# The scan's carried state turned on ScalarE, with a buffer of its own for the turned-back result

### Which function is being tuned?

```python
def sconv(x, phazor_c, last_conv_c):
    r = jnp.abs(phazor_c)
    p = jnp.tanh(r) * jnp.exp(1j * jnp.angle(phazor_c))
    prog = p[None, :] ** jnp.arange(L, dtype=jnp.float32)[:, None]
    ...   # causal convolution of x with prog, by FFT
    conv = conv + last_conv_c[None, None, :] * prog[None] * p[None, None, :]
    return conv.real.astype(x.dtype)

# attention part, x is 2 x 2048 x 1024; DIM 128, DFF 512, 4 layers
h = einsum('blv,dv->bld', layernorm(x), Win) + bin
for each layer:
    y = sconv(silu(layernorm(h, l1w, l1b)), pr + 1j * pi, lr + 1j * li)
    h = h + y * scl
    y = layernorm(h, l2w, l2b)
    h = h + einsum(silu(einsum(y, w1) + b1), w2) + b2
x = x + einsum(layernorm(h), Wout) + bout
# second part: 4-bit weights, 1024 x 1024
w = (nibbles - 8) * scales + w_ortho
x = x + einsum('bsi,oi->bso', layernorm(x), w)
```

### What does the change do?

VectorE no longer copies the last column of `z` to `z_last`, and GpSimd no longer turns it. ScalarE does it with four activations that read the last column of `z` itself, in two dependent pairs. They stand in its queue behind the MLP's activations and ahead of the normalisation of the middle tile, which now waits for `state_ready` too. So that `z` stays readable, the turned-back result goes to `z_back`, a buffer of 4 KB per partition. GpSimd computes the negated sine once. The scratch memory for GpSimd's own DMA is set to 1024 bytes.

```diff
@@ -212,8 +212,9 @@
         power = sb("power", [P, LEVELS + 1, 2, LAYERS])
         decay = sb("decay", [P, LAYERS])
         state = sb("state", [P, LAYERS, BATCH, 2])
-        z_last = sb("z_last", [P, 2, 2])
-        turned = sb("turned", [P, 2, 2])
+        turned = sb("turned", [P, 2])
+        neg_sine = sb("neg_sine", [P, LAYERS])
+        z_back = sb("z_back", [P, 2, CHUNK])
         small = sb("small", [P, 14, LAYERS])
         pool_small = sb("pool_small", [P, 7, LAYERS])
 
@@ -285,7 +286,8 @@
         rstd_ready = [sem(f"rstd_ready{i}") for i in range(3)]
         shift_ready = [sem(f"shift_ready{i}") for i in range(3)]
         y_rotated, mixed = sem("y_rotated"), sem("mixed")
-        z_last_ready, z_last_turned, state_ready = sem("z_last_ready"), sem("z_last_turned"), sem("state_ready")
+        scanned, half_turned, state_ready = sem("scanned"), sem("half_turned"), sem("state_ready")
+        neg_sine_ready = sem("neg_sine_ready")
         yn_hi_ready, yn_lo_ready, fin_hi_ready, fin_lo_ready = (
             sem(q) for q in ("yn_hi_ready", "yn_lo_ready", "fin_hi_ready", "fin_lo_ready"))
         ff_used = sem("ff_used")
@@ -444,19 +446,6 @@
                 pool.wait_ge(rstd_ready[i], q + 1)
                 nc.gpsimd.tensor_tensor(shift[:, i, :], negmean[:, i, :], rstd[:, i, :],
                                         ALU.mult).then_inc(shift_ready[i], 1)
-
-            def carry(m):
-
-                l, st = layer(m), stream(m)
-                pool.wait_ge(z_last_ready, m + 1)
-                for i in range(2):
-                    nc.gpsimd.tensor_scalar(turned[:, i, :], z_last[:, m % 2, :], power[:, LEVELS, i, l:l + 1], None,
-                                            ALU.mult).then_inc(z_last_turned, 1)
-                pool.wait_ge(z_last_turned, 2 * (m + 1))
-                nc.gpsimd.tensor_tensor(state[:, l, st, 0:1], turned[:, 0, 0:1], turned[:, 1, 1:2],
-                                        ALU.add).then_inc(state_ready, 1)
-                nc.gpsimd.tensor_tensor(state[:, l, st, 1:2], turned[:, 0, 1:2], turned[:, 1, 0:1],
-                                        ALU.subtract).then_inc(state_ready, 1)
 
             power_steps = [0]
 
@@ -546,8 +535,10 @@
                     pool.wait_ge(deq_ready, w + 1)
                     pool.wait_ge(w_loaded[w % 2], 32 * (w // 2 + 1))
                     nc.gpsimd.tensor_tensor(w_nat[w % 2], w_deq, w_nat[w % 2], ALU.add).then_inc(w_ready, 1)
-                if m is not None and m + STAGES_PER_CHUNK < STAGES:
-                    carry(m)
+                if n == 0:
+
+                    nc.gpsimd.tensor_scalar(neg_sine[:, :], power[:, LEVELS, 1, :], -1.0, None,
+                                            ALU.mult).then_inc(neg_sine_ready, 1)
                 if mlp_of(n + 1) is not None:
                     root(1, mlp_of(n + 1))
                 if n > 0:
@@ -639,6 +630,22 @@
                     win_out(f // 2)
                 if f == TILES_PER_CHUNK - 1:
                     norm_ahead(f)
+
+            def carry(m):
+
+                l, st = layer(m), stream(m)
+                cos, sin = power[:, LEVELS, 0, l:l + 1], power[:, LEVELS, 1, l:l + 1]
+                if m == 0:
+                    act.wait_ge(neg_sine_ready, 1)
+                act.wait_ge(scanned, 2 * (m + 1))
+                z0, z1 = z[:, 0, CHUNK - 1:CHUNK], z[:, 1, CHUNK - 1:CHUNK]
+                nc.scalar.activation(turned[:, 0:1], z1, ACT.Copy, scale=sin).then_inc(half_turned, 1)
+                nc.scalar.activation(turned[:, 1:2], z0, ACT.Copy, scale=neg_sine[:, l:l + 1]).then_inc(half_turned, 1)
+                act.wait_ge(half_turned, 2 * (m + 1))
+                nc.scalar.activation(state[:, l, st, 0:1], z0, ACT.Identity, bias=turned[:, 0:1],
+                                     scale=cos).then_inc(state_ready, 1)
+                nc.scalar.activation(state[:, l, st, 1:2], z1, ACT.Identity, bias=turned[:, 1:2],
+                                     scale=cos).then_inc(state_ready, 1)
 
             def mixer_input(m):
                 b, k = TURN["mixer features", m]
@@ -704,9 +711,12 @@
                                                  scale=col("scales", w)).then_inc(deq_ready, 1)
                 if g is not None and filling(n):
                     normalise(2, g, n)
+                if m is not None and m + STAGES_PER_CHUNK < STAGES:
+                    carry(m)
                 if mid is not None:
                     if m is not None:
                         act.wait_ge(mixed, m + 1)
+                        act.wait_ge(state_ready, 2 * min(m + 1, STAGES - STAGES_PER_CHUNK))
                     if mid > 0:
                         bw, kw = TURN["middle", mid - 1, 1]
                         act.wait_ge(filled[bw], kw + 1)
@@ -1007,26 +1017,22 @@
 
                         b, k = TURN["middle", mid - 1, 1]
                         dve.wait_ge(filled[b], k + 1)
+                    if 0 < m <= STAGES - STAGES_PER_CHUNK:
+                        dve.wait_ge(state_ready, 2 * m)
                     for part in range(2):
                         vv.tensor_tensor(z[:, part, :], y[:, :], turn[:, l, part, :], ALU.mult).then_inc(y_rotated, 1)
                 if m is not None:
-                    scans = []
                     if m >= STAGES_PER_CHUNK:
                         dve.wait_ge(state_ready, 2 * (m - STAGES_PER_CHUNK + 1))
                     for part in range(2):
                         dve.wait_ge(y_rotated, 2 * m + part + 1)
-                        scans.append(step(vv.tensor_tensor_scan(
+                        vv.tensor_tensor_scan(
                             z[:, part, :], decay[:, l:l + 1].to_broadcast([P, CHUNK]), z[:, part, :],
-                            state[:, l, st, part:part + 1], ALU.mult, ALU.add)))
+                            state[:, l, st, part:part + 1], ALU.mult, ALU.add).then_inc(scanned, 1)
                 if m is not None:
 
-                    settle(scans[1])
-                    if m + STAGES_PER_CHUNK < STAGES:
-                        if m >= 2:
-                            dve.wait_ge(z_last_turned, 2 * (m - 1))
-                        vv.tensor_copy(z_last[:, m % 2, :], z[:, :, CHUNK - 1]).then_inc(z_last_ready, 1)
-                        dve.wait_ge(z_last_ready, m + 1)
-                    back = [step(vv.tensor_tensor(z[:, part, :], z[:, part, :], turn[:, l, part, :], ALU.mult))
+                    dve.wait_ge(scanned, 2 * (m + 1))
+                    back = [step(vv.tensor_tensor(z_back[:, part, :], z[:, part, :], turn[:, l, part, :], ALU.mult))
                             for part in range(2)]
                     src = h_in if l == 0 else h
                     if l > 0:
@@ -1034,10 +1040,10 @@
                         b, k = TURN["W2", m - BATCH]
                         dve.wait_ge(drained[b], k + 1)
                     settle(back[0])
-                    step(vv.scalar_tensor_tensor(h[:, st, :], z[:, 0, :], col("scl", l), src[:, st, :],
+                    step(vv.scalar_tensor_tensor(h[:, st, :], z_back[:, 0, :], col("scl", l), src[:, st, :],
                                                  ALU.mult, ALU.add))
                     settle()
-                    vv.scalar_tensor_tensor(h[:, st, :], z[:, 1, :], col("scl", l), h[:, st, :],
+                    vv.scalar_tensor_tensor(h[:, st, :], z_back[:, 1, :], col("scl", l), h[:, st, :],
                                             ALU.mult, ALU.add).then_inc(mixed, 1)
                 if bk is not None:
                     residual("back", 0, bk)
@@ -1274,7 +1280,7 @@
     from concourse import mybir as _mybir
     from concourse.bass_utils import run_bass_kernel_spmd as _run
 
-    nc = _bacc.Bacc("TRN2", target_bir_lowering=False, num_devices=1)
+    nc = _bacc.Bacc("TRN2", target_bir_lowering=False, num_devices=1, dynamic_dma_scratch_size=1024)
     arrays, args = {}, []
     for name in _INS:
         a = _np.ascontiguousarray(inputs[name])
```

### What did one profiled run look like?

How to read it: one execution, slowest core, us unless ns; L and a number is a source line. 1 busy time by engine, 2 the same in 40 slices (tenths; PEclk the granted TensorE clock), 3 DMA queues, 4 the chain that set the end, 5 groups by cost and what they waited for, 6 DMA issues and landing times.

```text
span 922.6 us, 11595 instructions
## 1 busy us (share of the span) xinstructions
PE 842.0 (91%) x3826; PEld 637.8 (69%) x3826; DVE 605.2 (66%) x1257; ACT 439.3 (48%) x777; POOL 359.9 (39%) x534
## 2 busy tenths in 40 slices
PE   4777777777899999999999999999999999999998
PEld 4565454555577777787777777777777777788886
DVE  6757788777867676778767675756666666334442
ACT  4655665566745454546455555545444443322111
POOL 4546667655534343434434343422222222222210
PEclk9779797888999999999999999999999999999999
DMA  7222121121102111112112111111111111121211
GB/s 275 92 69 80 57 81 58 57 90 60 45 23 73 66 69 69 68 69 70 46 69 70 69 69 46 47 46 39 50 50 47 46 46 46 47 77 61 92 69 46
DMA packets 18705, 61.07 MB, mean 66 GB/s; under 512 B 1939, under 2 KB 3030, under 8 KB 18646
## 3 DMA queue, kind: packets, MB, share of 16 engines
q1 hardware_dynamic: 18596, 60.32, 18.7%
q10 hardware_dynamic: 50, 0.01, 0.0%
HBM read 43.55 MB, written 16.78 MB: 65 GB/s over the span
## 4 chain that ended last, share of the span: by engine, by line
PE 79%; DVE 8%; ACT 8%; issue 4%; POOL 0%; DMA 0%; ACTq 0%; POOLq 0%
PE bank L1097 14%; PE bank L1099 14%; PE bank L1098 14%; PE bank L1235 9%; PE bank L1144 7%; PE bank L1091 5%; PE bank L1084 4%; PE bank L1077 4%; PE bank L1217 3%; ACT normed L577 3%; PE bank L1218 3%; PE bank L1225 2%; DVE z_last L1027 2%; DVE z L1018 1%; DVE z L1011 1%
## 5 line engine op out<-in xcount | busy, mean ns | idle before, releaser
L1097 PE MATMUL bank<-w_hi,x_hi 128*128 128x512 f32 x512 | 210.5, 411 | 1.0 <-DVE x_lo L924 1.0
L1098 PE MATMUL bank<-w_lo,x_hi 128*128 128x512 f32 x512 | 202.2, 395 | 0.0
L1099 PE MATMUL bank<-w_hi,x_lo 128*128 128x512 f32 x512 | 202.2, 395 | 0.0
L695 ACT ACTIVATE ff<-bank,par 128x512 f32<-128x512 f32 x128 | 84.4, 686 | 158.3 <-PE bank L1225 158.3
L443 POOL TENSOR_TENSOR rstd<-var,minus_half 128x4 f32<-128x4 f32 x72 | 76.9, 1068 | 204.6 <-DVE var L867 204.5
L874 DVE TENSOR_TENSOR xr<-bank,xr 128x512 f32<-128x512 f32 x128 | 86.4, 689 | 92.8 <-PE bank L1099 92.8
L426 POOL TENSOR_TENSOR rstd_w<-var_w,minus_half 128x1 f32<-128x1 f32 x64 | 48.5, 758 | 239.7 <-DVE var_w L854 238.2
L1235 PE MATMUL bank<-ff,W2T 128*128 128x512 f32 x256 | 128.8, 602 | 5.9 <-ACT ff L695 5.8
L862 DVE BATCH_NORM_STATS2 bn<-bank 128x6 f32<-128x256 f32 x144 | 54.6, 420 | 92.0 <-PE bank L1077 91.5
L1099 PEld LDWEIGHTS bank<-w_hi,x_lo 128*128 128x128 f32 x512 | 96.1, 188 | 23.7
L577 ACT ACTIVATE normed<-bank,shift,rstd 128x128 f32<-128x128 f32 x288 | 108.2, 466 | 7.1 <-POOL shift L445 7.1
(11 more groups left out here) (134 smaller groups left out, 1355.0 us busy)
## 6 DMA issues: line engine op xcount, KB each, us to landing
xr<-in_L_attn_x_dram SPq DMA_DIRECT2D x36, 512.0 KB, 4.1
out_dram<-xr SPq DMA_DIRECT2D x32, 512.0 KB, 2.9
xin<-in_L_attn_x_dram SPq DMA_DIRECT2D x26, 512.0 KB, 3.3
xr<-in_L_ffn_w_ortho_dram SPq DMA_DIRECT2D x8, 512.0 KB, 3.3
xr<-n_L_ffn_base_packed_dram SPq DMA_DIRECT2D x8, 256.0 KB, 3.6
xr<-in_L_attn_W_dram SPq DMA_DIRECT2D x1, 1024.0 KB, 5.1
z<-in_L_attn_Win_dram SPq DMA_DIRECT2D x1, 512.0 KB, 8.2
normed<-in_L_attn_Wout_dram SPq DMA_DIRECT2D x1, 512.0 KB, 6.4
```

Of the source, the lines that this page charges most:

```text
L695: nc.scalar.activation(ff[:, j % 2, :], bank[b][:, :], ACT.Silu, bias=col("b1", layer(c) * FT + j)).then_inc(drained[b], 1)
L1097: mm(ps, hi, w_h, start=first, stop=False)
L1098: mm(ps, hi, w_l, start=False, stop=False)
L1099: return mm(ps, lo, w_h, start=False, stop=last)
```

### How long did it take before?

| | us |
|---|---|
| median of 3 runs | 920.46 (919.26 to 920.56) |
| the profiled execution's own time | 924.39 |
| its span in the profile | 922.6 |
| TensorE busy | 842.0 (91%) |
| VectorE busy | 605.2 (66%) |
| ScalarE busy | 439.3 (48%) |
| GpSimd busy | 359.9 (39%) |
| chain that ended last | PE 79%, DVE 8%, ACT 8%, issue 4% |

### Did it help?

Slower: a run takes 1.6% more time than it did.

| | before | after |
|---|---|---|
| median, us | 919.89 (919.26 to 920.56, 4 runs) | 934.26 (933.90 to 934.46, 4 runs) |
| the profiled execution's own time, its span | 924.39, 922.6 | 933.90, 932.1 |
| TensorE busy | 842.0 (91%) | 837.0 (90%) |
| ScalarE busy | 439.3 (48%) | 465.8 (50%) |
| GpSimd busy | 359.9 (39%) | 292.7 (31%) |

The ratio of the times is 1.0156, with a 95% interval of 1.0140 to 1.0172: the change costs 14.4 us. The profiled execution of before was itself 4.5 us above the median. That excess lies in the fill: with the stages counted from 0, `h` of stage 9 ends at 243.19 us before and at 236.76 after, 6.4 us apart.

The account below looks back on a forecast made before the run. TensorE was taken to bound the full pipeline, and a chain of waits through VectorE the fill, up to about 240 us. The sum was 920.5 - 17.3 + 9.8 = 913.0 us, with 8 chances in 10 between 904 and 921.

Parts of the forecast that it names:

- TensorE bounds the full stages, and only its waits cost there: Once the pipeline is full, TensorE's queue runs without a gap, so only a wait of TensorE costs time.
- The normalisation into `z` has next to no slack: Full stages: `z` ends at 489.60, TensorE starts its transposes at 489.74, so the slack is about nil.
- The four activations cost 0.65 us a stage, 9.8 us in all: ScalarE, ahead of the normalisation into `z`: 0.65 us lost in each of 15 full stages, 9.8 us.
- The copy's 17.3 us in the fill are all saved: VectorE in the fill: about 8 long z_last copies, 2.16 us each with gap, lie on the chain; all 17.3 saved.
- The way to the other side: Fill: turn-back multiply waits for GpSimd's addition, nothing gained, 9.8 us remain: 930 us; slower by over 0.2% had 0.15.

### Why was the prediction wrong?

The main cause of the 14.4 us is the place of the new ScalarE work. In each of the 15 stages that have both a middle tile and a carry, the four small activations stand between the MLP's last activation and the normalisation into `z`, and TensorE waits 1.03 us for it, 15.5 us in all, where the kernel before had a single such wait of 0.6 us. With the same activations moved ahead of the MLP's, into an idle gap of ScalarE, in all of these stages but the first, the kernel took 919.3 us beside 920.7 of the kernel before. The gain that was to pay for it, from taking a copy off VectorE while the pipeline fills, did not come.

**TensorE bounds the full stages, and only its waits cost there: right.** TensorE's busy time from 350 to 400 us fell from 50.00 us to 47.98, at a granted clock of 1.00 both times.

**The normalisation into `z` has next to no slack: right.** It began 1.25 us later, and TensorE was held for 1.01 us of that in the stage at 390 us, so the slack was some 0.2 us. The number of such stages, 15, was right too.

**The four activations cost 0.65 us a stage, 9.8 us in all: the term was too small.** They delayed the normalisation by 1.25 us and cost 1.03 us, 15.5 us in all. The estimate took 195 ns for each, from an activation of 128x4 whose scale and bias are constants. The activations of the carry take 284 and 281 ns with the scale as a column in memory, and 387 and 372 ns with both scale and bias as columns, and from the start of the first to the start of the normalisation 1.25 us pass. The Trainium skill, "ScalarE: Activation LUTs", section "What ACT_TABLE_LOAD costs", states 186 ns with constants and about 93 ns more for each pointer operand of one column, beside the time by element; the trace agrees, with 195, 284 and 387 ns.

**The copy's 17.3 us in the fill are all saved: wrong, and the step that turned the sign.** In the traces 0.2 us were saved in each of eight stages, 1.6 us in all. The eight long copies were not long by their work but waited for GpSimd's addition to end: one of them began at 118.33 us, under an addition, and ended at 120.48, just after that addition's end at 120.46. The instruction behind the copy, the first turn-back multiply, now meets the same addition: its greatest duration is 2.68 us where it never was over 0.69, and the first of these multiplies is long in all eight stages. With the addition cut to one column, the changed kernel took 917.1 us and its multiplies 0.69 us, and the kernel before took 902.1 us and its copies 0.17 us. With the copy gone and `z_back` there, but the column turned on GpSimd as before, the kernel took 918.5 us beside 920.8: the missing copy is worth some 2 us, 4 at most.

**The way to the other side, the multiply waiting for the addition as the copy did, at 930 us: this is what happened.** Its time was low mainly by the undersized ScalarE term, 9.8 us in place of 15.5; against that it left out the 1.6 us of the fill. It was given too little weight, for two reasons that don't hold. "The multiply's duration never left 681 to 693 ns" is true of the kernel before, but there the copy stood ahead of it in the queue and had already waited, so that no multiply ever started under an addition. "The scan ran 0.8 us into the addition unhindered" is also true, but that scan had started first, at 117.03 us against 117.50. It was the addition that waited: cut to a single column it still took 0.78 us when it began under a scan, and ended with it (at 113.55 us, the scan at 113.56), where two other operations of GpSimd, on one column and on four, take 0.19 and 0.20.

The Trainium skill, "SBUF — State Buffer", section "Who interferes with whom", states that a VectorE instruction with two inputs in SBUF contends with a GpSimd instruction that reads SBUF, and that whichever starts first goes through while the other blocks. This trace agrees: the turn-back multiply reads `z` and `turn`, both in SBUF, began under the addition at 115.33 us and ended at 118.00, 0.55 us after the addition's end at 117.45. The number of inputs does not decide alone, for the copy, which has one, waited too. The trace also has a case where nobody waits. In the timeline of the kernel before, a subtraction of VectorE with one input in a PSUM bank runs in the midst of a GpSimd addition, and neither is longer than usual:

```profile
417.66 2.38 POOL L438 TENSOR_TENSOR xr<-xr,bout_rows 128x1024 f32<-128x1024 f32 x1
...
418.31 1.29 DVE L924 TENSOR_TENSOR x_lo<-bank,x_hi 128x512 fp32r<-128x512 f32 x2 [0.56 <-ACT x_hi L728]
```

### What carries over to other kernels?

An instruction that is long only at times is probably a wait seen as duration. Before its time is counted as saved, ask what it waited for and whether the next instruction in the queue would have to wait for the same; if it would, the gain is the instruction's short duration and no more. And when small work is moved to an engine with idle time, it is the place in that engine's queue that decides: the same four activations cost 15.5 us behind the MLP's activations and nothing ahead of them, but in the one stage where the scan ended late the early place stopped TensorE for 5.2 us.

### What did the runs show of the hardware that was not expected?

- A copy of two elements per partition took 2.15 us, and a multiply of 512 took 2.68 us, when they started under a GpSimd addition of 1024 elements. The copy ended as the addition did: 117.50 + 2.96 = 120.46 us for the addition, 118.33 + 2.15 = 120.48 for the copy. The multiply, which takes 0.69 us by itself, ended 0.55 us after it.
- The wait runs the other way too. GpSimd's addition of 1024 columns takes 2.95 us when it begins under a running scan, and another addition of the same shape 2.38 us elsewhere; one of a single column takes 0.78 us when it begins under a scan.
- An activation on one column takes 0.28 us with the scale as a column in memory and 0.37 to 0.39 us with scale and bias so; with constants, on four columns, it took 0.195 us.
